# Twelve-stage transformer kernel: first products of seven stages in two token halves, and the second self-attention's latents tile by tile

**Trace summary.** How to read it: one execution, slowest core, us unless ns; L and a number is a source line. 1 busy time by engine, 2 the same in 40 slices (tenths; PEclk the granted TensorE clock), 3 DMA queues, 4 the chain that set the end, 5 groups by cost and what they waited for, 6 DMA issues and landing times.

```text
span 2501.1 us, 35432 instructions
## 1 busy us (share of the span) xinstructions
PE 2317.3 (93%) x13163; PEld 1944.3 (78%) x13173; DVE 1535.2 (61%) x2566; ACT 1167.5 (47%) x2182; POOL 1081.3 (43%) x857
## 2 busy tenths in 40 slices
PE   7999998999998999999799898799779999988996
PEld 6899976887786779998688676688458999877883
DVE  5677745655225777774587755534744777447777
ACT  3467632443332346665344356444334666533433
POOL 2455522543444765552255307956201555224440
PEclk9999999999999999999899998899989999999998
DMA  7422221221333222215633253222043221423320
GB/s 256 159 93 98 85 86 35 71 63 39 88 96 145 85 76 83 68 52 178 191 108 119 71 178 101 78 89 77 17 167 106 68 80 56 158 80 103 95 83 17
DMA packets 87981, 244.01 MB, mean 98 GB/s; under 512 B 8868, under 2 KB 26276, under 8 KB 79505
## 3 DMA queue, kind: packets, MB, share of 16 engines
q1 hardware_dynamic: 75520, 186.82, 22.3%
q0 software_dynamic: 12304, 55.08, 6.7%
HBM read 211.43 MB, written 22.05 MB: 93 GB/s over the span
## 4 chain that ended last, share of the span: by engine, by line
PE 65%; DVE 20%; issue 7%; ACT 6%; DMA 1%; POOL 1%; ACTq 0%; SPq 0%; DVEq 0%; POOLq 0%
PE banks L781 14%; PE bank L781 11%; DVE arena L2376 7%; PE bank L986 5%; PE banks L1439 5%; PE bank L1165 5%; DVE arena_r L2483 4%; ACT arena_r L1636 3%; PE bank L1464 2%; PE banks L1136 2%; PE banks L982 2%; PE bank L1396 2%; PE banks L1120 2%; PE banks L1151 2%; PE banks L1150 2%
## 5 line engine op out<-in xcount | busy, mean ns | idle before, releaser
L3001 POOL TENSOR_TENSOR arena<-arena 128x1024 f32<-128x1024 f32 x192 | 363.8, 1895 | 430.5 <-DVE arena L2380 430.5
L781 PE MATMUL bank<-arena_r 128*128 128x256 f32 (+1 forms) x2747 | 446.1, 309 | 4.8 <-POOL arena_r L3065 2.5
L781 PEld LDWEIGHTS bank<-arena_r 128*128 128x128 f32 x2747 | 369.8, 190 | 25.9 <-issue 4.0
L1636 ACT ACTIVATE arena_r<-bank 128x512 fp32r<-128x512 f32 x448 | 264.0, 594 | 228.7 <-PE bank L948 170.4
L2483 DVE TENSOR_TENSOR arena_r<-bank,arena_r 128x512 fp32r<-128x512 f32 x384 | 263.5, 686 | 38.6 <-ACT arena_r L1636 37.8
L1636 ACT ACTIVATE arena<-banks 128x512 f32<-128x512 f32 (+3 forms) x274 | 156.5, 575 | 262.9 <-PE banks L781 73.8
L781 PE MATMUL banks<-arena_r,kv_r 128*128 128x512 f32 x768 | 256.2, 414 | 1.3 <-DVE arena L2436 1.3
L1654 ACT ACTIVATE arena<-banks,arena 128x1024 f32<-128x1024 f32 x192 | 214.5, 1117 | 76.3 <-DVE arena L2376 75.1
L2376 DVE TENSOR_REDUCE arena<-banks 128x1 f32<-128x1024 f32 x192 | 234.6, 1222 | 2.8 <-PE banks L781 1.0
L781 PE MATMUL banks<-arena_r 128*128 128x512 f32 (+1 forms) x901 | 226.2, 395 | 10.1 <-DVE arena_r L2579 3.0
L948 PE MATMUL bank<-const,arena 128*128 128x128 f32 x1536 | 229.6, 272 | 5.1 <-DVE kvT_r L2371 2.4
(11 more groups left out here) (329 smaller groups left out, 4406.0 us busy)
## 6 DMA issues: line engine op xcount, KB each, us to landing
arena_r<-kvx SPq DMA_DIRECT2D x32, 1024.0 KB, 5.0
kvx<-arena_r SPq DMA_DIRECT2D x8, 2048.0 KB, 6.7
wo<-in_o_a SPq DMA_DIRECT2D x64, 256.0 KB, 2.6
wq_pair<-in_o_x SPq DMA_DIRECT2D x48, 320.0 KB, 4.6
wq<-in_q_a SPq DMA_DIRECT2D x48, 256.0 KB, 2.7
wq_pair<-in_q_x SPq DMA_DIRECT2D x16, 704.0 KB, 4.0
wq_pair<-in_q_x SPq DMA_DIRECT2D x8, 1216.0 KB, 5.4
arena<-in_q_x SPq DMA_DIRECT2D x8, 1216.0 KB, 5.5
```

The source lines that it names most:

```text
L781: m = pe.matmul(out, w, a, start=start and n == 0, stop=stop and n == len(parts) - 1)
L1636: act.activation(out, in_, ACT.Copy).then_inc(sem(name), 1)
L3001: pool.tensor_tensor(probs[n % 4], probs[n % 4], xinv[n % 4].broadcast_to([P, LK]), ALU.mult).then_inc(sem("normed_x"), 1)
```

**Starting point.**

| | before |
|---|---|
| time, median of 3 runs | 2500.29 us (2498.9 to 2503.01) |
| the profiled execution's own time | 2502.9 us |
| its span in the profile | 2501.1 us |
| TensorE matmul (PE) busy | 2317.3 us, 93% |
| VectorE (DVE) busy | 1535.2 us, 61% |
| ScalarE (ACT) busy | 1167.5 us, 47% |
| GpSimd (POOL) busy | 1081.3 us, 43% |
| chain that ended last | PE 65%, DVE 20%, issue 7%, ACT 6% |
| mean granted TensorE clock | 0.97 of full |

**Reference program.**

```python
x = x + stage(_layernorm(x))       # twelve times, one after the other

# second self-attention (a1): what its first products compute
c_q  = _rmsnorm(x @ Wq_down, q_norm_w)      # 512 -> 96
c_kv = _rmsnorm(x @ Wkv_down, kv_norm_w)    # 512 -> 128
# first products of the others: x @ Wkv_down (a0, a3), x @ w_gate.T (f0),
# x @ w1 (f1), x @ Wq (x1, x2), x @ Wk (a2)
```

**Patch.** In seven stages (a0, f0, x1, f1, x2, a2, a3) the first product takes its high token parts in two halves of 256 columns: all matmuls with high tokens for the first two tiles once `xn_hi` stands at two, then the same for the other two tiles once it stands at four; then, after all four low tiles, the low parts with 512 columns as before. The number of these high matmuls goes from 8 to 16 (in f1 from 4 to 8). The waits for all four high tiles ahead of the stage's first work on TensorE are gone. In a1 the latents of tile t take their high parts once the high part of that tile is there, and their low parts one tile later; they lie in banks 6 and 7 in place of 2 and 3.

```diff
--- before.py
+++ after.py
@@ -772,12 +772,19 @@
                 for t in range(TT):
                     pe.matmul(acc[t][:, :], zerob[:, 0:P], zerob[:, :], start=True, stop=False)
 
-            def three(out, parts, start=True, stop=True, first=None):
-
-
+            def three(out, parts, start=True, stop=True, first=None, highs=2 * KT):
+
+
+                if first:
+                    n0 = KT * before(first, "xsplit")
+                    for half in range(2):
+                        pe.wait_ge(sem("xn_hi"), n0 + 2 * half + 2)
+                        to = slice(256 * half, 256 * half + 256)
+                        for n, (w, a) in enumerate(parts[:highs]):
+                            pe.matmul(out[:, to], w, a[:, to], start=start and half == n == 0, stop=False)
+                    pe.wait_ge(sem("xn_lo"), n0 + KT)
+                    start, parts = False, parts[highs:]
                 for n, (w, a) in enumerate(parts):
-                    if first and n == 2 * KT:
-                        pe.wait_ge(sem("xn_lo"), KT * (before(first, "xsplit") + 1))
                     m = pe.matmul(out, w, a, start=start and n == 0, stop=stop and n == len(parts) - 1)
                 return m
 
@@ -855,9 +862,7 @@
 
                 def head(h):
                     pe.wait_ge(sem("wq_lo"), H + h + 1)
-                    if h == 0:
-                        pe.wait_ge(sem("xn_hi"), KT * (before(st, "xsplit") + 1))
-                    else:
+                    if h:
                         pe.wait_ge(sem("qk_lo"), h)
                     three(bank[4][:, :], [(w[:, k * P:(k + 1) * P], a[:, k, :]) for w, a in
                                           ((wq1_hi, xr_hi), (wq1_lo, xr_hi), (wq1_hi, xf_lo)) for k in range(KT)],
@@ -1064,12 +1069,19 @@
                     if st != "a1":
                         from_tokens(5, *chunk(0), first=st).then_inc(sem("latent_ready"), 1)
                         return
-                    parts = [chunk(0), chunk(1)]
-                    for t in range(TT):
-                        at_t = slice(t * P, (t + 1) * P)
-                        out = bank[2 + t // 2][:, (t % 2) * 256:(t % 2 + 1) * 256]
-                        m = three(out, [(a[:, k, at_t], parts[k // 2][i][:, k % 2 * 256:(k % 2 + 1) * 256])
-                                        for a, i in ((xa_hi, 0), (xf_lo, 0), (xa_hi, 1)) for k in range(KT)])
+                    parts, n0 = [chunk(0), chunk(1)], KT * before(st, "xsplit")
+
+                    def tile(t, part, name, which, start=False, stop=False):
+                        pe.wait_ge(sem(name), n0 + t + 1)
+                        return three(bank[6 + t // 2][:, (t % 2) * 256:(t % 2 + 1) * 256],
+                                     [(part[:, k, t * P:(t + 1) * P], parts[k // 2][i][:, k % 2 * 256:(k % 2 + 1) * 256])
+                                      for i in which for k in range(KT)], start=start, stop=stop)
+
+                    for t in range(TT + 1):
+                        if t < TT:
+                            tile(t, xa_hi, "xn_hi", (0, 1), start=t % 2 == 0)
+                        if t:
+                            m = tile(t - 1, xf_lo, "xn_lo", (0,), stop=t % 2 == 0)
                     m.then_inc(sem("latent_ready"), 1)
 
                 def turn_latent():
@@ -1168,10 +1180,6 @@
                             m.then_inc(sem("acc_ready"), 1)
                     m.then_inc(sem("out_done"), 1)
 
-                if st == "a1":
-                    pe.wait_ge(sem("xn_lo"), KT * (before(st, "xsplit") + 1))
-                else:
-                    pe.wait_ge(sem("xn_hi"), KT * (before(st, "xsplit") + 1))
                 latent()
                 rope(0)
                 if st == "a0":
@@ -1399,7 +1407,6 @@
                             m.then_inc(sem("acc_ready"), 1)
                     m.then_inc(sem("out_done"), 1)
 
-                pe.wait_ge(sem("xn_hi"), KT * (before("a2", "xsplit") + 1))
                 pe.wait_ge(sem("x_added"), TT * STAGES.index("a2"))
                 for g in range(G):
                     keys(g)
@@ -1429,22 +1436,17 @@
                     pe.wait_ge(sem(name + "_lo"), f0 + i + 1)
                     return [w_hi[w], w_lo[w]] if split else [w_hi[w]]
 
-                def product(b, parts, first=False):
+                def product(b, parts, first=None):
 
                     terms = [(p, xh) for p in parts] + [(parts[0], xl)]
-                    for n, (w, x_part) in enumerate(terms):
-                        if first and x_part is xl:
-                            pe.wait_ge(sem("xn_lo"), KT * (before(st, "xsplit") + 1))
-                        for k in range(KT):
-                            m = pe.matmul(bank[b][:, :], w[:, k * P:(k + 1) * P], x_part[:, k, :],
-                                          start=n == k == 0, stop=n == len(terms) - 1 and k == KT - 1)
-                    return m
+                    return three(bank[b], [(w[:, k * P:(k + 1) * P], x_part[:, k, :]) for w, x_part in terms for k in range(KT)],
+                                 first=first, highs=len(parts) * KT)
 
                 def gate(i, first=False):
                     parts = weight(0, "wg", i)
                     if not first:
                         pe.wait_ge(sem("silu_done"), f0 + i)
-                    product(0, parts, first).then_inc(sem("gate_ready"), 1)
+                    product(0, parts, st if first else None).then_inc(sem("gate_ready"), 1)
 
                 def up(i, first=False):
                     parts = weight(1, "wu", i)
@@ -1872,7 +1873,7 @@
                     if st == "a1":
                         for t in range(TT):
                             for w in range(2):
-                                src = bank[2 + t // 2][:, (t % 2) * 256 + w * P:(t % 2) * 256 + (w + 1) * P]
+                                src = bank[6 + t // 2][:, (t % 2) * 256 + w * P:(t % 2) * 256 + (w + 1) * P]
                                 act.activation(junk[:, 0:P], src, ACT.Square, accum_out=veps[:, 2 * t + w:2 * t + w + 1]
                                                ).then_inc(sem("squares"), 1)
                                 act.wait_ge(sem("squares"), 2 * t + w + 1)
@@ -2568,7 +2569,7 @@
                         for w in range(2):
                             dve.scalar_tensor_tensor(
                                 out=clat[:, t, w * P:(w + 1) * P],
-                                in0=bank[2 + t // 2][:, (t % 2) * 256 + w * P:(t % 2) * 256 + (w + 1) * P],
+                                in0=bank[6 + t // 2][:, (t % 2) * 256 + w * P:(t % 2) * 256 + (w + 1) * P],
                                 scalar=rstd[:, 2 * t + w:2 * t + w + 1], in1=row(("norm_q", "norm_kv")[w]),
                                 op0=ALU.mult, op1=ALU.mult).then_inc(sem("clat_done"), 1)
```

**Outcome.** About level: a run takes 0.4% less time than it did.

| | before | after |
|---|---|---|
| time, median | 2502.69 us (2498.9 to 2508.01, 7 runs) | 2493.3 us (2491.16 to 2496.43, 7 runs) |
| ratio, 95% interval | | 0.996 (0.9945 to 0.9976) |
| the profiled execution's own time | 2502.9 us | 2496.43 us |
| its span | 2501.1 us | 2494.6 us |

Timed again on two other occasions, the changed kernel gave 0.9942 (0.9927 to 0.9957) and, beside 24 runs of before, 0.9961 (0.9948 to 0.9973). The last is 9.8 us of 2503.46.

A forecast was written before the change was run, and what follows sets the result against it. TensorE was taken to bound each stage's start, transposes then first product. Idle of 5 x 0.69 + 0.88 + 1.41 = 5.7 us, less 0.6 for narrower matmuls, gave about 5.1 us: 2495.3 us, range 2491 to 2499.5.

The forecast's parts named there:

- Which stages gain: Idle before the first product goes: 0.69 us each in a0, f0, x2, a2, a3, 0.88 in x1, 1.41 in a1, none in f1.
- The size of an early start: At the stages' starts, each first product was to gain exactly the idle read before it, 5.7 us in sum.
- two wrong terms: The idle counted as gain at the first products of f0 and x2, 0.69 us each.
- The narrow matmuls: In the first products, two halves cost 0.24 us for 0.23, so 0.1 us a stage, 0.6 in all.
- The clock, the step that failed: At a0's start TensorE runs at its lower clock; work drawn forward is worth half, or more if the clock rises sooner.
- losses: Some of the early start may be lost where VectorE or the weights set the pace afterwards; no size given.

**Why the prediction was right in its direction and too small in its size.**

The prediction was 2495.3 us (2491 to 2499.5), 5 us of gain, and the changed kernel took 2493.3 us, 9.4 less than before in the first timing and 9.8 less beside 24 runs of before (ratio 0.9961, 0.9948 to 0.9973). That the time came within 2 us of the forecast is in part luck: the kernel before stood at 2500.29 us by three runs then and at 2502.69 by seven, and the gain was nearly twice the one forecast. The main cause is the earlier waits: with every old wait put back and all else of the change kept, the kernel took 2503.58 against 2503.46 us (ratio 1.0001, 0.9989 to 1.0014). They work in two ways. First products start earlier, 4.95 us in all by the traces, and TensorE, which no longer idles right behind the transposes of a0, f0, x1, a1, a2 and a3, spends less time at its lower clock, worth some 4 us by the estimates below.

- **Which stages gain.** The prediction counted 0.69 us each in a0, f0, x2, a2 and a3, 0.88 in x1, 1.41 in a1 and nothing in f1. In f0 and x2 the first product starts no sooner. f0's idle was misread: it was 0.91 us, ahead of matmuls of zeros. Its product still waits for GpSimd's low part of its first weight, as it already did before the change (0.84 us of idle then, 0.86 after); x2's own function has a wait for all four high tiles that the change does not touch, and the 0.69 us are still there. Both could be read beforehand: the one in the row of f0's first product, the other in the diff, in which x2's wait isn't among the lines taken away. f1 started its first product 10.7 us after its norm's aggregate in both traces, as predicted.
- **The size of an early start.** The stages that do gain start earlier by more than the idle in a0, a1, a2 and a3, and by less in x1. Measured from the first transpose, the first product came after 3.32 us in place of 4.36 in a0, 3.15 for 3.64 in x1, 3.32 for 5.09 in a1, 3.38 for 4.29 in a2 and 3.33 for 4.07 in a3: 1.04 + 0.49 + 1.77 + 0.91 + 0.74 = 4.95 us. A row's idle is counted from the end of the last matmul, but a matmul that waits for nothing is issued before that end: 3.32 us after the first transpose, whose group ends at 3.67. So 5.7 predicted, 4.95 found, with two wrong terms (1.4 us) in part made up by larger others; that the two sums are so close is luck.
- **The narrow matmuls.** 0.1 us a stage was a fair bound: sixteen with 256 columns took 2.18 us in f0 where eight with 512 took 2.14, and 3.78 for 3.78 in x2 at the lower clock.
- **The clock, the step that failed.** The prediction saw that a0's first eight matmuls ran at the lower clock, said that a rise that comes sooner without the idle would make the gain larger, and then let that cancel against losses. It did not cancel. With the idle filled by matmuls of zeros, and no product started sooner, the kernel before took 0.9989 of its time (0.998 to 0.9999), 2.8 us less. In eleven traces, six stages in each (a0, f0, x1, a1, a2, a3), the rise came 8 us or more behind the first transpose in 7 of 26 cases with idle right behind the transposes, and in none of 41 without. The Trainium skill, in "TensorE: Matmul & The Clock Gate", section "A second HAM failure mode: psum-queue depth-cycling", tells of a kernel whose TensorE idles briefly between groups of matmuls often enough that its clock keeps moving between its two levels. The 7 against none here are single late rises and no such moving back and forth; they agree in that short idles matter.

The clock's part can be estimated from the mean granted clock of every execution: as the lower level is half of the full speed, twice the shortfall times the span is the time at the lower level. Over 62 executions of the kernel before that was 150 us on the mean, and executions with more of it took longer, by 0.23 us for each us (correlation 0.82). The changed kernel spent 132 us there (18 executions). By that slope the clock gave an estimated 4.0 us of the 10.9 us between the two means, and some 7 us came without it. With the idle filled by zeros the kernel before spent 144 us there, 1.2 us by the slope. With the seven stages changed and a1 as before, the time at the lower level was 152 and 146 us in two timings, beside 150 and 148 before, yet the kernel took 0.9982 and 0.9972: on balance the clock gave little there, and the rise in a1 was late in both traces (9.25 and 9.5 us).

What a late rise costs, from the length of a stage (from its norm's aggregate to the next one's):

| stage | idle, late rise | idle, early rise | no idle, product starts early |
|---|---|---|---|
| a0 | 223.55, 223.59 | 221.01, 221.30 | 218.69 to 220.19, mean 219.56 of 6 |
| a1 | 216.58, 216.75 | 212.12, 214.80 | 210.23 to 212.74, mean 211.52 of 6 |

So a late rise costs 2.4 us in a0 and 3.2 in a1 on the mean, and two of four traces with idle had one in each of the two (in a1 both with the seven stages changed, none with the kernel before): a rough estimate of 1.2 + 1.6 us, with some 1 us more from the single late rises that the traces have in x1 (444.14 us long with it, 441.67 to 441.82 with idle and an early rise), f0 and a2. With 4.95 us of earlier starts that comes to 8.7 us, inside the measured 6.8 to 13.0.

What stays open: the share of the clock rests on these estimates and on the interval of 0.3 to 5.0 us. The mean time to the rise differs little (4.8 us with idle, 4.5 without): with idle it came either before the idle's end or 8 us and more after the first transpose, without idle anywhere from 2.75 to 6.25. In the trace of the changed kernel's first timing it even came 1.25 to 3.25 us later than in that of the kernel before in f0, x1, a1, a2 and a3, and sooner in a0 alone.

f1 was 85.1 to 86.4 us long in all seven traces with the narrow first product, 87.6 to 87.9 in the other four, 2.1 us on the mean. The kernel with the old waits has that too and shows no gain, so it is not counted; but up to 2.8 us would fit that kernel's interval, and it spent 154 us at the lower clock beside 148, so f1 may be part of the 7 us. Why f1 is shorter was not tried.

That the whole gave 0.9942 in one timing and 0.996 in two others goes for the most part with the clock: at 0.9942 the changed kernel spent 126 us at the lower level and the kernel before 154, in the last timing 136 and 148. By the slope that is some 3.4 of the 4.3 us between the two gains.

**What to carry to other kernels.**

Before an idle is counted as gain, read what the first instruction behind it would wait for next, and look for the same wait elsewhere in the code: of seven stages two kept their idle or changed it for another, and when x2's was filled with matmuls of zeros, the next stage's transposes came 4.0 us sooner but its first product only 0.6 us, just behind GpSimd's part of its weight. A short idle of TensorE just after it has resumed work can cost more than its length where its clock has not risen yet, 2.4 to 3.2 us in the stages here where the rise was late: fill it or start the next product, and look for a second idle behind the first. Where single executions differ by as much as the change is worth, time the parts and the whole on one chip.

**What the runs showed of the hardware that was not expected.**

- An idle of 0.69 to 1.41 us, behind 3.6 to 3.7 us of transposes at 1.2 GHz, went with rises of the clock 8.0 to 9.5 us after the first transpose, always in x2 (10 of 10) and now and then in six other stages (7 of 26; in the other 19 the clock had risen before the idle ended). Without idle right behind the transposes the rise came after 2.75 to 6.25 us (41 of 41 in the six stages, and x2 when filled). In f1, where an idle of 0.77 to 1.66 us follows a few short matmuls behind the transposes, it came after 9.0 to 12.25 us in nine of eleven traces.
- The time of one and the same kernel went with its time at 1.2 GHz: 0.23 us longer for each us there, over 62 executions (correlation 0.82).
- Matmuls with a weight load each, 256 and 512 columns wide, cost in proportion to their columns: sixteen of the one took what eight of the other did, at either clock (2.18 and 2.14 us at 2.4 GHz, 3.78 and 3.78 at 1.2 GHz).
- Filling matmuls of zeros in bf16 kept the clock's rise from being late as well as the kernel's own products did: 3.25 to 6.25 us in the six stages filled.
